# Half of the x product of the top layer moved from the encoders to the head of the last stage

## The chip, the core and the metric

The kernel runs on one core of a Trainium2 chip. The metric is the device time of one execution in microseconds (us), as the median of several runs. The engines named below are TensorE (PE, its weight load PEld), VectorE (DVE), ScalarE (ACT), GpSimd (POOL) and SyncE (SP, which only issues DMAs here).

## The reference, cut to what matters

B is 1024 rows, x has 2048 features, N is 4 tokens, D is 512.

```
enc(W1, b1, g, be, W2, b2): h = gelu(ln(x @ W1.T + b1) * g + be);  return (h @ W2.T + b2)   # 2048 -> 2048 -> 4 x 512
sr, si = enc(er_...), enc(ei_...)                 # two encoders
... complex attention over the 4 tokens, output projection, int_Wr/int_Wi per token -> R, I
f = cos(phase between tokens i and j) * strength  # strength is gathered from tables
sup_r, sup_i = sum over i, j of f * R[j], f * I[j], normalised
amp = |sup @ meas|;  z = gelu(ln(amp @ post_W.T + post_b))
h = concat([z, x], axis=1)                        # 512 + 2048
h = relu(h @ W_top1 + b_top1)                     # W_top1: 2560 x 512
h = relu(h @ W_top2 + b_top2);  y = h @ W_top3
```

The change concerns `x @ W_top1[512:]`, the part of the first top layer that depends on x alone: 1024 x 2048 times 2048 x 512.

## The kernel before, in words

All numbers are f32. There are four stages, each a block of its own: every engine has its own instruction list in a block, engines talk through semaphores, and a block ends when all engines have ended their lists. The order on each engine is the order of the code.

**Encoders** (`encoders`, to about 1535 us of the span). x is held transposed on chip in two halves of 512 rows, as two parts: `act_hi` (rounded to the short f32r format) and `act_lo` (the rest). Weights come in tiles of 128 output features, 1 MB each in two pieces `raw`; ACT makes `w_hi` (L222), POOL `w_lo` (L206), and PE multiplies with three f32r matmuls in place of one f32 matmul: hi*hi, lo*hi, hi*lo (L416 to L418). A tile is 16 slices of features by 3, 48 matmuls of 512 columns. For each half of the rows the tiles come in five runs: R1 (first layer of the first encoder, 16 tiles), I1 (first layer of the second, 16), TX (`x @ W_top1[512:]`, 4 tiles, `XP`), R2 and I2 (second layers, 16 each). Under I1 the layer norm and gelu of the first encoder run on DVE and ACT, and their result (`hid_hi`, `hid_lo`, L368) must be complete before R2. TX tiles go with the bias added (L390) to `stage` and from there to the DRAM scratch `hx_scratch` (L144).

**Attention** and **interaction** (`attention`, `interact`) follow. The interaction works through 8 units (token n, half h), each with an output projection (`wops`) and four tiles of 128 rows (`kps`, L1308 to L1310). For each tile ACT and DVE make z, the unit vector u and a flag f, and SP stores them to `z_scratch`, `u_scratch` and `f_scratch` (L1114, L1124, L1119). At the end SP waits for the last of these stores (L1147 to L1149) before the block can end.

**Last stage** (`finish`, from 2777.04 us). It goes through 8 chunks of 128 rows. For chunk c SP loads `unit`, `flag` and `z` (two buffers each). DVE makes the cosines (`products`, L1608 and L1612; `flags`, L1619 to L1627), ACT and DVE the coefficients (L1518, `sums` L1635) and the products with z (L1642), which PE sums and transposes (`turn_sup`, L1700), multiplies with the measurement weights (`measure`, L1711) and norms (L1721). A round of PE also holds `turn_amp` and `post` of chunk c-1 and `turn_y`, `top1`, `top2`, `top3` of chunk c-2. Here matmuls are plain f32. `top1` adds the x part with one matmul of `hx` by the identity (L1757). SP loads chunk c (from c = 2 on) once `cos_set` says that the cosines of chunk c-2 are done (L1494 and after), and behind everything that stands earlier in its list.

Of the kernel before, what the change touches and what calls it, by code (L numbers as in the profile page):

```python
# [31 lines left out]
P = 128  # L32
B, IN, HID, D, N, H, OUT = 1024, 2048, 2048, 512, 4, 8, 512
HD = D // H
HB = 512
# [5 lines left out]
CREDIT = 2  # L41


def encoders(nc, sems, x_t, enc_w, enc_bias, ln_gb, s_dram, hx_dram):
    L1 = HID // P
    XP = 512 // P
# [7 lines left out]
    with ExitStack() as ctx:  # L54
# [65 lines left out]
        def _(sp):  # L120
# [43 lines left out]
            for h in range(HALVES):  # L164
# [4 lines left out]
                for st in (TX, R2, I2):  # L169
# [12 lines left out]
                    with sp.Fori(1, tiles // 2) as i:  # L182
                        load_tile(h, first + 2 * i)
                        load_tile(h, first + 2 * i + 1)
                        for u in range(2):
                            store(h, st, 2 * i - 2 + u, u)
# [839 lines left out]
LEAST = 1e-34  # L1026


def interact(nc, sems, head, wo_bias, int_w, o_dram, z_dram, u_dram, f_dram):
# [3 lines left out]
    ZB = 3  # L1033

    with ExitStack() as ctx:
# [50 lines left out]
        z_stored = [sem(f"z_stored{b}") for b in range(ZB)]  # L1086
        f_stored = [sem(f"f_stored{b}") for b in range(2)]
        u_stored = sem("u_stored")
# [7 lines left out]
        def _(sp):  # L1096
# [65 lines left out]
        def _(act):  # L1162
# [44 lines left out]
            for k, n, h in units:  # L1207
# [143 lines left out]
def finish(nc, sems, st, meas_w, post_w, post_b, post_gb, top1_w, top2_w, top3_w, top2_b, z_dram, u_dram, f_dram, hx_dram, out):  # L1351
# [9 lines left out]
    with ExitStack() as ctx:  # L1361
# [13 lines left out]
        z = sb("z", [P, 2, 2, N, D])  # L1375
        unit = sb("unit", [P, 2, 2, N, D])
        flag = sb("flag", [P, 2, N, D])
# [9 lines left out]
        y = sb("y", [P, D])  # L1387
# [3 lines left out]
        z_t = sb("z_t", [P, DT, P])  # L1391
# [12 lines left out]
        h1 = sb("h1", [P, T1, P])  # L1404
        h2 = sb("h2", [P, T2, P])
# [7 lines left out]
        z_in = [sem(f"z_in{v}") for v in range(2)]  # L1413
        u_in = [sem(f"u_in{v}") for v in range(2)]
        made = sem("made4")
        meas_in, post_in, top_in, y_stored = sem("meas_in"), sem("post_in"), sem("top_in"), sem("y_stored")
        TOP_IN = 16 * (4 + HALVES * T1)
        part_set = sem("f_part_set")
        part_one = sem("f_part_one")
        part_two = sem("f_part_two")  # L1420
# [91 lines left out]
        def _(act):  # L1512
# [38 lines left out]
            def gelu(c):  # L1551
                if c == 0:
                    act.wait_ge(post_in, 48)
# [332 lines left out]
```

## Time and profile before

| | us |
|---|---|
| median of 3 runs | 3143.75 (3140.13 to 3144.35) |
| the profiled execution itself | 3140.79 |
| its span, first to last instruction | 3139.0 |
| PE busy | 2922.5 (93%) |
| DVE busy | 1458.2 (46%) |
| start of the last stage (first load of SP) | 2777.04 |

The profiled execution took 1.8 us more than its span; sums below are made against its 3140.79 us. A matmul is listed with its own duration, start to end, but matmuls overlap: what a stream of them costs is the distance between starts. In the names of the trace, `out<-in` gives what an instruction writes and reads.

### The profile page before, as it was taken

The page shows a single profiled execution, that of the slowest core. Times are in us where ns is not written, and L with a number is a line of the kernel's source. Part 1 is how long each engine was busy: PE and PEld are TensorE (multiplying, and loading weights), DVE is VectorE, ACT ScalarE, POOL GpSimd, SP SyncE. Part 2 cuts the span into 40 slices and gives each one's busy share as a digit, 9 for nine tenths or more (in the row PEclk, how much of TensorE's full clock was granted, in tenths as well). Part 3 has the DMA queues.
Part 4 walks back from the last instruction along what each step waited for, and adds up shares of the span by engine and source line. Part 5 has one row for each costly group of instructions (what it writes and reads, how often), then busy time and mean ns, then how long its engine had stood idle before and what let it go on. Part 6 is the DMA issues. An engine that isn't in the chain of part 4 may idle for free. (4 is left out here: it accounts for less than half of the span.)

```text
span 3139.0 us, 41878 instructions
## 1 busy us (share of the span) xinstructions
PE 2922.5 (93%) x14880; PEld 2393.5 (76%) x14880; DVE 1458.2 (46%) x1621; ACT 1034.7 (33%) x1319; POOL 819.0 (26%) x346
## 2 busy tenths in 40 slices
PE   8999999999999999999799999999969999936998
PEld 7888788787888878778688888888758778824666
DVE  2135534412114544531244444444457777778970
ACT  3123422412112332332233333333334444412433
POOL 4444444343444444444350000000020011000000
PEclk9999999999999999999899999999979999968999
DMA  4223244544223234444613333333254554374310
GB/s 153 95 94 98 90 134 136 192 137 145 94 95 99 88 101 145 129 147 141 214 55 82 82 103 107 93 94 106 93 170 184 182 203 151 141 291 168 161 63 1
DMA packets 237766, 396.95 MB, mean 126 GB/s; under 512 B 16625, under 2 KB 153841, under 8 KB 227954
## 3 DMA queue, kind: packets, MB, share of 16 engines
q1 hardware_dynamic: 236658, 395.74, 38.4%
q8 instruction: 55, 0.90, 0.1%
q0 software_dynamic: 1024, 0.07, 0.1%
q14 instruction: 29, 0.24, 0.0%
HBM read 284.59 MB, written 111.15 MB: 126 GB/s over the span
## 5 line engine op out<-in xcount | busy, mean ns | idle before, releaser
L206 POOL TENSOR_TENSOR w_lo<-raw,w_hi 128x1024 fp32r<-128x1024 f32 x272 | 674.9, 2481 | 849.9 <-ACT w_hi L222 849.9
L416 PE MATMUL acc<-act_hi,w_hi 128*128 128x512 f32 x1664 | 652.8, 392 | 28.8 <-DVE act_lo L378 14.4
L418 PE MATMUL acc<-act_hi,w_lo 128*128 128x512 f32 x1664 | 649.9, 391 | 0.0
L417 PE MATMUL acc<-act_lo,w_hi 128*128 128x512 f32 x1664 | 649.6, 390 | 0.0
L222 ACT ACTIVATE w_hi<-raw 128x1024 fp32r<-128x1024 f32 x272 | 287.9, 1059 | 947.4 <-PE acc L418 937.1
L416 PEld LDWEIGHTS acc<-act_hi,w_hi 128*128 128x128 f32 x1664 | 313.8, 189 | 100.2 <-DVE act_lo L378 15.8
L417 PEld LDWEIGHTS acc<-act_lo,w_hi 128*128 128x128 f32 x1664 | 313.8, 189 | 65.9 <-issue 1.0
L418 PEld LDWEIGHTS acc<-act_hi,w_lo 128*128 128x128 f32 x1664 | 313.6, 188 | 65.6
L908 PE MATMUL proj<-s_hi,wt_hi 128*128 128x512 f32 x512 | 205.5, 401 | 20.0 <-DMA s_lo<-s_scratch 15.8
L326 DVE TENSOR_SCALAR stage<-acc,bias 128x512 fp32r<-128x512 f32 x64 | 47.8, 746 | 364.6 <-PE acc L418 364.1
L659 POOL TENSOR_TENSOR pt<-w_t,mask 128x2048 f32<-128x2048 f32 x16 | 60.4, 3774 | 599.5 <-DVE w_t L859 599.5
L416 PE MATMUL acc<-hid_hi,w_hi 128*128 128x512 f32 x512 | 201.3, 393 | 6.0 <-POOL w_lo L206 6.0
L909 PE MATMUL proj<-s_lo,wt_hi 128*128 128x512 f32 x512 | 201.2, 393 | 0.0
L910 PE MATMUL proj<-s_hi,wt_lo 128*128 128x512 f32 x512 | 201.1, 393 | 0.0
L418 PE MATMUL acc<-hid_hi,w_lo 128*128 128x512 f32 x512 | 199.3, 389 | 0.0
L417 PE MATMUL acc<-hid_lo,w_hi 128*128 128x512 f32 x512 | 199.2, 389 | 0.0
L313 DVE TENSOR_SCALAR y_r<-acc,bias 128x512 f32 x32 | 24.0, 751 | 285.8 <-PE acc L418 285.8
L1308 PE MATMUL kps<-m_hi,a_hi 128*128 128x512 f32 x384 | 149.4, 389 | 0.0
L1309 PE MATMUL kps<-m_lo,a_hi 128*128 128x512 f32 x384 | 149.4, 389 | 0.0
L1310 PE MATMUL kps<-m_hi,a_lo 128*128 128x512 f32 x384 | 149.4, 389 | 0.0
L908 PEld LDWEIGHTS proj<-s_hi,wt_hi 128*128 128x128 f32 x512 | 97.3, 190 | 43.8 <-issue 19.0
L1308 PE MATMUL wops<-head_o_hi,head_wo_hi 128*128 128x512 f32 x256 | 103.2, 403 | 26.1 <-ACT a_raw L1176 13.5
(196 smaller groups left out, 4664.8 us busy)
## 6 DMA issues: line engine op xcount, KB each, us to landing
raw<-in_enc_w SPq DMA_DIRECT2D x272, 512.0 KB, 3.5
s_scratch<-stage SPq DMA_DIRECT2D x128, 256.0 KB, 4.3
s_hi<-s_scratch SPq DMA_DIRECT2D x16, 1024.0 KB, 4.8
s_lo<-s_scratch SPq DMA_DIRECT2D x16, 1024.0 KB, 6.9
o_scratch<-o_out SPq DMA_DIRECT2D x128, 128.0 KB, 2.4
o_scratch<-o_low SPq DMA_DIRECT2D x128, 128.0 KB, 2.4
head_o_hi<-o_scratch SPq DMA_DIRECT2D x16, 1024.0 KB, 8.3
head_o_lo<-o_scratch SPq DMA_DIRECT2D x16, 1024.0 KB, 10.4
```

The lines of the kernel that those rows point to most:

```text
L206: pool.tensor_tensor(dst, raw[:, u, :], hi.bitcast(F32), ALU.subtract).then_inc(lo_done, 1)
L222: act.activation(dst, raw[:, u, :], ACT.Copy).then_inc(hi_done, 1)
L416: pe.matmul(acc[u][:, :], wh, hi[:, kk, :], start=kk == 0, stop=False)
L417: pe.matmul(acc[u][:, :], wh, lo[:, kk, :], start=False, stop=False)
L418: last = pe.matmul(acc[u][:, :], wl, hi[:, kk, :], start=False, stop=kk == KT - 1)
L659: pool.tensor_tensor(pt[:, :, :].rearrange("p a (n b) -> p (a n) b", b=GB), w_t[:, :].unsqueeze(2).broadcast_to([P, R, GB]), mask[:, :].un ...
L908: pe.matmul(out, a_hi, b_hi, start=first, stop=False)
L909: pe.matmul(out, a_hi, b_lo, start=False, stop=False)
L910: return pe.matmul(out, a_lo, b_hi, start=False, stop=last)
L1308: pe.matmul(out, a_h, b_h, start=first, stop=False)
L1309: pe.matmul(out, a_h, b_l, start=False, stop=False)
L1310: return pe.matmul(out, a_l, b_h, start=False, stop=last)
```

## The change

`XT = 2` of the four TX tiles stay in the encoders. The other two (256 of the 512 output features) are computed in the last stage, before anything else on PE, from x and the weights loaded again from DRAM: eight steps of 256 input features, each with 1 MB of x (both halves) and 256 KB of weights in two buffers. In a step PE runs 2 slices x 2 halves x 2 feature tiles = 8 plain f32 matmuls of 512 columns, into four PSUM banks that the chunks use later (`mea_r`, `mea_i`, `postp`, `zp`). ACT then adds the bias and writes `hx` (`keep_x`), and PE waits for that before the first `measure`.

The buffers `unit`, `flag` and `z` now lie at a fixed place over the interaction's `head` region, whose weights and inputs are used up once the last output projection is done. ACT issues the loads of unit, flag and z of chunk 0 and unit and flag of chunk 1 in the last unit of the interaction. SP no longer waits for the stores at the end of the interaction, but in the last stage, ahead of the loads of chunk 2. On DVE, `products(1)` comes before `sums(0)`. The buffers `y`, `z_t`, `h1` and `h2` now lie in `x_raw`.

```diff
 def encoders(...):
-    XP = 512 // P
+    XP = XT
...
-                    with sp.Fori(1, tiles // 2) as i:
...
+                    if tiles > 2:
+                        with sp.Fori(1, tiles // 2) as i:
...
 def interact(...):     # SP, end of the stage
             store_u(TILES - 1)
-            for b in range(ZB):
-                sp.wait_ge(z_stored[b], 16 * len(range(b, TILES, ZB)))
-            for b in range(2):
-                sp.wait_ge(f_stored[b], 16 * TILES // 2)
-            sp.wait_ge(u_stored, 16 * TILES)
...
                     roots(t + m)
+                    if m == 0 and k + 1 == UNITS:
+                        act.wait_ge(wo_done, 2 * DT * UNITS)
+                        done = BT * (UNITS - 2) + 2
+                        for b in range(ZB):
+                            act.wait_ge(z_stored[b], 16 * len(range(b, done, ZB)))
+                        for b in range(2):
+                            act.wait_ge(f_stored[b], 16 * done // 2)
+                        act.wait_ge(u_stored, 16 * done)
+                        load_unit(act, last_head, u_dram, f_dram, 0)
+                        load_z(act, last_head, z_dram, 0)
+                        load_unit(act, last_head, u_dram, f_dram, 1)
...
 def finish(...):
+        x_raw = sb("x_raw", [P, 2, HALVES, 2, HB])
+        xw_raw = sb("xw_raw", [P, 2, 2, 512 - XT * P])
+        x_acc = [[mea[0], mea[1]], [postp, zp]]
...
-            load_unit(0)
-            load_z(0)
+            def load_step(q):
+                v = q % 2
+                if q >= 2:
+                    sp.wait_ge(x_step_done, q - 1)
+                for h in range(HALVES):
+                    sp.dma_start(x_raw[:, v, h].rearrange("p a b -> p (a b)"), x_t[h, q]).then_inc(x_step_in[v], 16)
+                sp.dma_start(xw_raw[:, v], topx_w[q]).then_inc(x_step_in[v], 16)
+
+            load_step(0)
+            load_step(1)
+            sp.dma_start(x_bias[:, :], topx_b).then_inc(post_in, 16)
+            load_z(sp, last_head, z_dram, 1)
+            load_step(2)
             for r in range(2):
                 sp.dma_start(mw[:, r, :], meas_w[r]).then_inc(meas_in, 16)
-            load_unit(1)
-            load_z(1)
+                load_step(3 + r)
...
+            for q in range(5, STEPS):
+                load_step(q)
...
             for h in range(HALVES):
-                for t in range(T1):
+                for t in range(XT):
...
+            def keep_x():
+                act.wait_ge(post_in, 64)
+                act.wait_ge(x_step_done, STEPS)
+                for h in range(HALVES):
+                    for t in range(T1 - XT):
+                        act.activation(hx[:, h * HB // P:(h + 1) * HB // P, XT + t, :],
+                                       x_acc[h][t][:, :].rearrange("p (c b) -> p c b", b=P), ACT.Identity,
+                                       bias=x_bias[:, t:t + 1]).then_inc(hx_set, 1)
+
             first_coefficients(0)
             first_coefficients(1)
+            keep_x()
...
             products(0)
             flags(0)
+            products(1)
             sums(0)
-            products(1)
             flags(1)
...
             def measure(c, r, x):
+                if c == 0 and r == 0 and x == 0:
+                    pe.wait_ge(hx_set, HALVES * (T1 - XT))
...
+            def x_step(q):
+                v = q % 2
+                pe.wait_ge(x_step_in[v], 48 * (q // 2 + 1))
+                for a in range(2):
+                    for h in range(HALVES):
+                        for t in range(T1 - XT):
+                            last = pe.matmul(x_acc[h][t][:, :], xw_raw[:, v, a, t * P:(t + 1) * P], x_raw[:, v, h, a, :],
+                                             start=q == 0 and a == 0, stop=q == STEPS - 1 and a == 1)
+                last.then_inc(x_step_done, 1)
+
+            for q in range(STEPS):
+                x_step(q)
```

The list of SP at the start of the last stage, before the change (`w` is `w1`, `w2` and `w3`, weights of the top layers):

```order
L1466 DMA unit<-u_scratch 128x4096
L1468 DMA flag<-f_scratch 128x2048
L1473 DMA z<-z_scratch 128x4096
L1479 DMA mw<-in_meas_w 128x2048 x2
L1466 DMA unit<-u_scratch 128x4096
L1468 DMA flag<-f_scratch 128x2048
L1473 DMA z<-z_scratch 128x4096
L1482 DMA pw<-in_post_w 128x2048
```

After the change the same place reads as follows, and further down, behind the last step of x, come the loads of chunk 2:

```order
L1509 DMA x_raw<-in_x_t 128x1024 x2
L1510 DMA xw_raw<-in_topx_w 128x512
L1509 DMA x_raw<-in_x_t 128x1024 x2
L1510 DMA xw_raw<-in_topx_w 128x512
L1514 DMA x_bias<-in_topx_b 128x2
L1059 DMA last_z<-z_scratch 128x4096
```

```order
L1509 DMA x_raw<-in_x_t 128x1024 x2
L1510 DMA xw_raw<-in_topx_w 128x512
L1525 DMA w<-in_top_w 128x2048
L1526 DMA w<-in_top_w 128x1024
L1527 DMA w<-in_top_w 128x2
L1528 DMA b<-in_top_b 128x2
L1532 DMA hx<-hx_scratch 128x4x128 x4
L1051 DMA last_unit<-u_scratch 128x4096
L1053 DMA last_flag<-f_scratch 128x2048
```

The loads of chunk 0 are gone from here, and the loads of chunk 2 now stand behind eight steps, of which the last waits for PE's sixth.

On PE, the last stage began before the change with the first chunk (a row with x16 stands for 16 matmuls of the program):

```order
L1700 MATMUL turn_r<-ident,z 128x128 x16
L1700 MATMUL turn_i<-ident,z 128x128 x16
L1711 MATMUL mea_r<-mw,sup_t 128x512 x8
L1711 MATMUL mea_i<-mw,sup_t 128x512 x8
L1721 MATMUL small<-ones,sup_sq 128x1 x8
```

Now the last four of the 64 matmuls of x stand ahead of it:

```order
L1840 MATMUL mea_r<-x_raw,xw_raw 128x512
L1840 MATMUL mea_i<-x_raw,xw_raw 128x512
L1840 MATMUL postp<-x_raw,xw_raw 128x512
L1840 MATMUL zp<-x_raw,xw_raw 128x512
L1756 MATMUL turn_r<-ident,last_z 128x128 x16
L1756 MATMUL turn_i<-ident,last_z 128x128 x16
L1769 MATMUL mea_r<-mw,sup_t 128x512 x8
```

Nothing of a chunk runs on PE before the 64 are through.

On ACT, in the last unit of the interaction, five loads now stand between the work on its first tile and on its second:

```order
L1227 ACTIVATE root<-sq,least 128x512
L1228 ACTIVATE f_out<-sq,ones 128x512
L1051 DMA last_unit<-u_scratch 128x4096
L1053 DMA last_flag<-f_scratch 128x2048
L1059 DMA last_z<-z_scratch 128x4096
L1051 DMA last_unit<-u_scratch 128x4096
L1053 DMA last_flag<-f_scratch 128x2048
L1215 ACTIVATE z_out<-kps 128x512
```

ACT issued no DMA before.

## Rows read from the trace of the kernel before

**Rows 1.** The page: busy time by engine, TensorE's granted clock in 40 slices.

```profile
PE 2922.5 (93%) x14880; PEld 2393.5 (76%) x14880; DVE 1458.2 (46%) x1621; ACT 1034.7 (33%) x1319; POOL 819.0 (26%) x346
PEclk9999999999999999999899999999979999968999
```

**Rows 2.** Timeline of PE in the encoders: start, duration, engine, line, instruction.

```profile
375.49 0.39 PE L416 MATMUL acc<-act_hi,w_hi 128*128 128x512 f32 x1
375.72 0.39 PE L417 MATMUL acc<-act_lo,w_hi 128*128 128x512 f32 x1
375.94 0.39 PE L418 MATMUL acc<-act_hi,w_lo 128*128 128x512 f32 x1
376.17 0.39 PE L416 MATMUL acc<-act_hi,w_hi 128*128 128x512 f32 x1
```

**Rows 3.** Timeline of DVE around the TX tiles of the first half.

```profile
366.14 2.12 DVE L368 TENSOR_TENSOR hid_lo<-ln_tmp,hid_hi 128x512 f32 x2 [1.69 <-ACT hid_hi L254]
...
378.72 0.75 DVE L390 TENSOR_SCALAR stage<-acc,bias 128x512 f32<-128x512 f32 x1 [7.30 <-PE acc L418]
...
411.17 0.75 DVE L390 TENSOR_SCALAR stage<-acc,bias 128x512 f32<-128x512 f32 x1 [9.94 <-PE acc L418]
```

**Rows 4.** Stretches: length, busy of PE, PEld, DVE, ACT, POOL; clock, DMA share, GB/s.

```profile
380.00:422.00 42.00, 42.00 (x186) 34.74 (x185) 2.25 (x3) 7.49 (x8) 18.67 (x8) 1.00 0.38 115
2744.00:2774.00 30.00, 19.06 (x85) 15.45 (x83) 23.51 (x17) 8.98 (x12) 0.00 (x0) 0.90 0.37 140
2787.00:2837.00 50.00, 9.10 (x64) 8.93 (x64) 44.21 (x36) 4.91 (x7) 0.00 (x0) 0.60 1.02 392
```

**Rows 5.** Waits from 2777 us to the end: who for whom, total, times, longest.

```profile
PE turn_r L1700 <- DVE z L1642: 52.7, 1, 52.7
DVE part L1608 <- DMA flag<-f_scratch: 14.0, 1, 14.0
```

**Rows 6.** Waits of SP from 2700 us on.

```profile
SPq L1149 <- DMA u_scratch<-u_out: 2.4, 1, 2.4
```

**Rows 7.** Timeline of SP around the start of the last stage.

```profile
2773.53 0.51 SPq L1124 DMA_DIRECT2D u_scratch<-u_out  x1
2777.04 0.33 SPq L1466 DMA_DIRECT2D unit<-u_scratch  x1
...
2782.77 8.46 SPq L1485 DMA_DIRECT2D w<-in_top_w  x1
```

**Rows 8.** Timeline of ACT in the last unit of the interaction.

```profile
2743.14 0.71 ACT L1202 ACTIVATE f_out<-sq,ones 128x512 f32<-128x512 f32 x1
2746.78 0.60 ACT L1189 ACTIVATE z_out<-kps 128x512 f32<-128x512 f32 x1 [2.93 <-PE kps L1310]
```

**Rows 9.** The chain of work that ended last: start, duration, what.

```profile
2787.51 3.50 DVE part L1608 x3
...
2804.84 2.94 ACT coef L1518 x4
...
2848.02 3.40 DVE part L1608 x3
...
2903.98 0.64 PE ampp L1729 x4
...
2931.13 1.68 PE small L1721 x16
2932.80 3.68 PE turn_r L1700 x32
2936.48 3.57 PE turn_i L1700 x32
2940.06 0.45 PE ampp L1729 x4
...
2941.27 3.67 PE postp L1738 x8
...
2949.41 6.87 PE mea_r L1711 x16
...
3103.78 1.69 PE small L1721 x16
```

**Rows 10.** Timeline of PE and ACT around the first chunk.

```profile
2815.78 5.52 PE L1700 MATMUL turn_r<-ident,z 128*128 128x128 f32 x32 [52.72 <-DVE z L1642]
2821.14 3.74 PE L1700 MATMUL turn_i<-ident,z 128*128 128x128 f32 x32
...
2837.85 0.57 ACT L1525 ACTIVATE sup_t<-turn_r 128x512 f32<-128x512 f32 x1
...
2839.53 8.96 PE L1711 MATMUL mea_r<-mw,sup_t 128*128 128x512 f32 x16 [14.65 <-ACT sup_t L1527]
```

**Rows 11.** Issues of DMAs: count, KB each, median us from issue to landing.

```profile
u_scratch<-u_out SPq DMA_DIRECT2D x32, 512.0 KB, 3.1
y_i<-in_x_t SPq DMA_DIRECT2D x16, 512.0 KB, 8.0
mw<-in_meas_w SPq DMA_DIRECT2D x2, 1024.0 KB, 17.3
```

More of the change, by code:

```diff
@@ L181, in _ @@
                             load_x(h + 1, q)
-                    with sp.Fori(1, tiles // 2) as i:
[L183 to L186, printed above, removed]
+                    if tiles > 2:
+                        with sp.Fori(1, tiles // 2) as i:
+                            load_tile(h, first + 2 * i)
+                            load_tile(h, first + 2 * i + 1)
+                            for u in range(2):
+                                store(h, st, 2 * i - 2 + u, u)
                     before = st
@@ L1026, with finish_head, sem, load_unit @@
 LEAST = 1e-34
-def interact(nc, sems, head, wo_bias, int_w, o_dram, z_dram, u_dram, f_dram):
+ZB = 3
+Last = namedtuple("Last", "unit flag z u_in z_in z_stored f_stored u_stored")
+def finish_head(nc, sems):
+    at = nc.sbuf_base
+    plane = 4 * D
+    def sem(name):
+        return sems.enter_context(nc.semaphore(name))
+    return Last(
+        unit=nc.alloc_sbuf_tensor_at("last_unit", [P, 2, 2, N, D], F32, offset=at),
+        flag=nc.alloc_sbuf_tensor_at("last_flag", [P, 2, N, D], F32, offset=at + 4 * N * plane),
+        z=nc.alloc_sbuf_tensor_at("last_z", [P, 2, 2, N, D], F32, offset=at + 6 * N * plane),
+        u_in=[sem(f"u_in{v}") for v in range(2)], z_in=[sem(f"z_in{v}") for v in range(2)],
+        z_stored=[sem(f"z_stored{b}") for b in range(ZB)], f_stored=[sem(f"f_stored{b}") for b in range(2)],
+        u_stored=sem("u_stored"))
+def load_unit(engine, last, u_dram, f_dram, c):
+    v = c % 2
+    engine.dma_start(last.unit[:, v].rearrange("p r n d -> p (r n d)"),
+                 u_dram[c].rearrange("p r n d -> p (r n d)")).then_inc(last.u_in[v], 16)
+    engine.dma_start(last.flag[:, v].rearrange("p n d -> p (n d)"),
+                 f_dram[c].rearrange("p n d -> p (n d)")).then_inc(last.u_in[v], 16)
+def load_z(engine, last, z_dram, c):
+    v = c % 2
+    engine.dma_start(last.z[:, v].rearrange("p r n d -> p (r n d)"),
+                 z_dram[c].rearrange("p r n d -> p (r n d)")).then_inc(last.z_in[v], 16)
+def interact(nc, sems, last_head, head, wo_bias, int_w, o_dram, z_dram, u_dram, f_dram):
     UNITS = HALVES * N
@@ L1032, in interact @@
     BT = HB // P
-    ZB = 3
     with ExitStack() as ctx:
@@ L1085, in interact @@
         unit_set = sem("unit_set")
-        z_stored = [sem(f"z_stored{b}") for b in range(ZB)]
-        f_stored = [sem(f"f_stored{b}") for b in range(2)]
-        u_stored = sem("u_stored")
+        z_stored, f_stored, u_stored = last_head.z_stored, last_head.f_stored, last_head.u_stored
         block = ctx.enter_context(nc.Block())
@@ L1373, in wait @@
                 engine.wait_ge(semaphore, count)
-        z = sb("z", [P, 2, 2, N, D])
-        unit = sb("unit", [P, 2, 2, N, D])
-        flag = sb("flag", [P, 2, N, D])
+        sb("heads", [P, 10, N, D])
+        z, unit, flag = last_head.z, last_head.unit, last_head.flag
         cos = sb("cos", [P, 2, 6, D])
@@ L1864, in lay_out @@
         "post_gb": np.stack([columns(rec("post_g")), columns(rec("post_be"))], axis=1),
+        "topx_w": g("W_top1")[OUT:, XT * P:].reshape(KT // 2, 2, P, 512 - XT * P).transpose(0, 2, 1, 3),
+        "topx_b": columns(g("b_top1")[XT * P:]),
         "top1_w": by_row(g("W_top1")[:OUT]),
```

71 lines of the change are left out of this document (35 added, 36 removed).

## The prediction, made before the changed kernel had run

> **What bounds the kernel now.** I read the page first. TensorE is busy for 2922.5 of 3139 us and VectorE for 1458.2 [rows 1], so outside of a few holes only work taken off PE can give time. The slices of the granted clock show two holes, a 7 and a 6 in tenths; the later one is the head of the last stage.
>
> Next the encoders. In the timeline PE starts a matmul every 0.227 us (375.49, 375.72, 375.94, 376.17), although each lasts 0.39 [rows 2]; the cost is the distance. 48 of them make a tile: 10.9 us. DVE empties the four TX tiles between 378.72 and 411.17, three distances, 10.8 us each, and each time it had waited for PE [rows 3]. The stretch 380 to 422 has PE busy for all of its 42 us at full clock (2.4 GHz), POOL for 18.7, DMA at 115 GB/s [rows 4]. So this place is bound by PE alone.
>
> Then the waits of the last stage: PE sat idle for 52.7 us before its first `turn_r`, for DVE; DVE sat 14.0 us for the first flags [rows 5]. The chain that ended last starts on DVE at 2787.51 and stays with DVE and ACT until 2903.98, when PE takes `ampp` of chunk 1; from there on it is PE, and the norm of chunk 2 ends at 2932.8, that of chunk 7 at 3105.5: five rounds of 34.5 us [rows 9]. The last stage is thus set by DVE up to 2903.98 and by PE after. What moves 2903.98 moves the end by as much.
>
> **Encoders: two tiles less per half.** Four tiles go, 4 x 48 x 0.227 = 43.5 us of PE (by DVE's distances 43.3). Does anything late turn up? R2 needs `hid_lo`, complete at 366.14 + 2.12 = 368.3 [rows 3], while R2's first matmul stands behind the TX tiles, near 411. Taken forward by 21.8 it is still some 21 us behind. The weight pipeline is the same for each tile and has cover (POOL 18.7 in 42 [rows 4]). The stores and ACT's and POOL's work of the tiles go too, beside PE. I take **-43.5 us**; from below only a stall of a us or two at the new joint.
>
> **End of the interaction.** SP's wait for the last `u_scratch` store was 2.4 us [rows 6] and goes, so the last stage starts at 2777.04 - 2.4 = 2774.6 [rows 7]; the wait now stands behind 50 us of other work in SP's list. ACT's five loads come after 2743.14 + 0.71, in an idle time of 2.93 us before its next `z_out` [rows 8]. An issue by ACT is nowhere in the trace. By SP's it is 0.33 to 0.51 us, so five are 2.1 and fit; the one long issue of SP, 8.46, came with much outstanding [rows 7] and is the other bound: behind ACT stand `z_out` of the next tile, DVE, and PE's tile after that. I take 0, since five issues do not fill a queue that had taken ten before the long one; kept for the range: +6.
>
> These loads are 8.4 MB (2 x 2048 + 1024 + 2048 + 1024 KB). The stores run at 140 GB/s there; the DMA engines did 392 GB/s over 50 us of plain loading [rows 4]. The 252 GB/s left move 7.7 MB until 2774.6; 0.7 MB spill over. Chunk 0 is long there, so DVE starts at once: 12.6 us before 2787.51.
>
> A store of `u_scratch` lands in 3.1 us [rows 11], and the next is written 8.5 us after; it may take twice as long without a wait. The trace has one queue of loads and stores only. The Trainium skill, "DMA: Bandwidth & Descriptors", Queues, rings and completion order, says that a DMA engine takes turns between queues packet by packet, so that a store of SP would not stand behind all of ACT's 8.4 MB. No row here can show that; if it were otherwise, rival 3 below is the result.
>
> **The 64 matmuls of x.** What does a plain f32 matmul of 512 columns cost? The trace lists `mea_r` x16 in 6.87 us [rows 9], which reads like 0.43 each. But the program has x8 there (the order of PE, above), and likewise x16 `turn_r` where the trace has x32: each f32 matmul leaves two records. So it costs 6.87 / 8 = 0.859 us, 3.8 times the 0.227 of the f32r kind, and a product costs 0.859 in place of 3 x 0.227 = 0.68. The change pays 64 x 0.859 = 55.0 us of PE for the 43.5 it removes; it can win only through the hole.
>
> The Trainium skill, "FP8 and Floating Point Precision", TensorE Precision Notes, has true f32 as four passes through the array. By this rule, a matmul would be 4 x 0.227 = 0.91 and the 64 some 58 us, 3 more than by the row; the trace agrees roughly, as the two records of 0.43 are each two passes of 0.215.
>
> Step 0 needs 0.7 + 1.31 MB: 5.1 us, and 1.8 of latency (a 0.52 MB store lands in 3.1, of which 1.3 is transfer [rows 11]): PE starts at 2781.6. PE is cold then, at half clock; the first `turn_r` took 5.52 against 3.74 for its twin, `mea_r` 8.96 against 6.87 [rows 9, 10], so cold starts cost 2 us. After that PE never waits: a step is 6.87 us of matmul, its load 1.31 MB in 3.3 plus 1.8, issued one step ahead. x ends at 2781.6 + 55.0 + 2 = **2838.6**. `keep_x` (4 ACT instructions of 0.6) lies beside `turn_sup(0)`.
>
> **PE's path to `ampp` of chunk 1.** Chunk 0: turn 7.3 (3.68 + 3.57), ACT's copies 1.7 (2837.85 to 2839.53 [rows 10]), measure 2 x 6.87, norm 1.7: 24.4. Chunk 1: turn 7.3, `ampp` with its copy 1.2, `postp` 3.7, measure 13.7, norm 1.7: 27.6. Then turn of chunk 2, 7.3 [rows 9]. Sum 59.3; PE can be at `ampp` of chunk 1 at 2897.9.
>
> **DVE's path.** DVE starts 12.6 early, and `products(1)` fills the 2.94 us in which it waited for ACT's coefficients at 2804.84 [rows 9]. Its `products(2)`, at 2848.02 before, could begin at 2832.5. But chunk 2 is loaded by SP behind everything. SP issues step 7 once PE's step 5 is done: 2838.6 - 2 x 6.87 = 2824.9. From there to the flags of chunk 2 it is 1.31 (step 7) + 1.57 (w) + 1.05 (hx) + 3.15 MB = 7.1 MB: 18.1 us at 392 GB/s, plus 1.8: **2844.8**. DVE waits 12 us for it; of its head start 3.2 us stay. From `products(2)` to `ampp` of chunk 1 it was 2903.98 - 2848.02 = 56.0 [rows 9]; now 2900.8, later than PE's 2897.9.
>
> **Sum.** The later of both is 2900.8 against 2903.98: **-3.2 us**; behind it the same rounds of PE. 3140.8 - 43.5 - 3.2 = **3094 us**. The profiled execution lies 3.0 under the median of the runs shown, inside their spread of 4, so I do not correct for it.
>
> **Rivals.**
> 1. *Chunk 2 comes later still* (17 in 100). SP's last issues are slow, as that of 8.46 us [rows 7], or hx in short pieces runs below 392 GB/s. Chunk 2 at 2853 in place of 2844.8 costs 8.5: 3102. For it: before, the queue was choked just here. Against: then 14 MB were outstanding, now under 5.
> 2. *One record is one matmul* (4). x takes 27.5 us, the loads become the bound: 21.8 MB from 2774.6 to the flags of chunk 2, 56 us, plus 3.5: 2834; the last stage gains 14: 3083. Against: the order has half as many rows as records.
> 3. *ACT's loads hold up the stores or ACT* (10). A store of u behind 8.4 MB waits 21 us or more, where 8.5 are free; or one issue takes 8.46. Either costs up to 10 in the last unit: 3100 to 3104.
> 4. *Slower than before* (3). The double buffer does not overlap: each step pays its landing and its matmuls in a row. Landing times in the trace are 8.0 us for 512 KB of x, 17.3 for `mw` in a full queue [rows 11]. With 17.3 + 6.87 = 24.2 a step, x ends at 2781.6 + 8 x 24.2 = 2975, PE is at `ampp` of chunk 1 at 3034.5, and the kernel takes 3140.8 - 43.5 + 130.5 = 3228. It decides from 13.3 us a step on, where 2781.6 + 8 x 13.3 + 59.3 lies 43.5 behind 2903.98. Against: step q+2 is issued while step q+1 multiplies.
> 5. *The four tiles' time is not gained* (2): R2 waits for something late. 3140.8 - 3.2 = 3138. Against: 21 us of cover.
>
> The forecast itself has 64 in 100, with a range of its own of 3089 to 3099: 3091 if loads are quicker and PE's 2897.9 sets the end, 3088 without the cold start and the spill, 3099 with chunk 2 some 5 us later. For 8 in 10 I take rivals 1 and 3 in: 3086 to 3106. A measurement of this kernel can tell 0.2%, some 6 us, from no change. Faster by more than that: 95 in 100; within: 2 (rival 5); slower: 3 (rival 4).
>
> **What the changed profile would show.** The evacuations of TX, two per half, and R2's start 21.8 us earlier, without a wait of PE for `hid_lo`; the last stage starting near 2774.6 - 43.5 = 2731.1. DVE's first product right there, no 14.0 us wait. 128 records for the 64 matmuls, 6.87 us per step, end of x near 2795. A wait of DVE of some 12 us at `products(2)` for the flags of chunk 2. `ampp` of chunk 1 near 2857, and five rounds of 34.5 behind it. I am wrong if a step takes under 4 or over 8 us, if DVE does not wait at chunk 2 or does so for over 20 us, or if the last unit of the interaction is longer than before.

## The result, and the profile after

The changed kernel takes 3106.61 us (median of 4 runs, 3106.06 to 3110.99); the kernel before took 3141.99 beside it (4 runs, 3140.13 to 3144.35). The ratio is 0.989, 95% interval 0.988 to 0.991: faster by about 1.1%. Forecast were 3094 us, with 3086 to 3106 as the range. The direction was right; some 47 us were expected and 35 came, which is 0.6 us above the upper end of the range.

The page of the changed kernel: its span, busy time by engine, the granted clock in 40 slices, and the DMA queues (packets, MB, share of the engines' span).

```profile
span 3104.4 us, 41624 instructions
PE 2928.6 (94%) x14816; PEld 2378.5 (77%) x14816; DVE 1454.5 (47%) x1617; ACT 1028.7 (33%) x1315; POOL 800.9 (26%) x338
PEclk9999999999999999999899999999989999989999
...
q1 hardware_dynamic: 235122, 391.55, 38.5%
q10 hardware_dynamic: 720, 8.39, 0.7%
```

Against [rows 1] the hole of 6 at the head of the last stage is an 8 or better: PE has the x matmuls there. A second queue, q10, is new: ACT's five loads, 8.39 MB in 720 packets, 11.7 KB each on average, beside SP's q1 with 1.7 KB.

To see where the difference in span went (3139.0 to 3104.4, 34.6 us), I cut both traces at three marks: the `f_scratch` store of the first tile of the interaction's last unit (2743.88 before, 2702.22 after), SP's first load of the last stage (2777.04 [rows 7], 2740.90 after), and the end. Call the second stretch the last unit, the third the last stage.

| stretch | before | after | difference | forecast |
|---|---|---|---|---|
| up to the last unit | 2743.88 | 2702.22 | -41.7 | -43.5 |
| last unit | 33.16 | 38.68 | +5.5 | -2.4 |
| last stage | 361.96 | 363.50 | +1.5 | -0.8 |
| sum | 3139.0 | 3104.4 | -34.6 | -46.7 |

So 12.1 us are missing: 7.9 in the last unit, 2.3 in the last stage, 1.8 before. The last unit first. These are the writes of `u_out` by DVE in its timeline after the change, one of the unit before and the four of the last unit (start, duration, engine, line, instruction, idle before and what ended it):

```profile
2694.97 1.22 DVE L1309 TENSOR_TENSOR u_out<-z_out,root 128x1024 f32<-128x1024 f32 x1
2705.01 1.23 DVE L1309 TENSOR_TENSOR u_out<-z_out,root 128x1024 f32<-128x1024 f32 x1
2721.42 1.23 DVE L1309 TENSOR_TENSOR u_out<-z_out,root 128x1024 f32<-128x1024 f32 x1 [7.90 <-DMA u_scratch<-u_out]
2729.95 1.22 DVE L1309 TENSOR_TENSOR u_out<-z_out,root 128x1024 f32<-128x1024 f32 x1
2738.48 1.23 DVE L1309 TENSOR_TENSOR u_out<-z_out,root 128x1024 f32<-128x1024 f32 x1
```

Within the unit two distances are 8.5 us, and one is 16.4. There is one buffer `u_out`; its next write waits until its store has landed. The store, issued by SP at 2706.26, is the one that met ACT's loads. SP's and ACT's issues, and how long stores of `u_scratch` took to land over the whole program:

```profile
2706.26 0.51 SPq L1155 DMA_DIRECT2D u_scratch<-u_out  x1
...
2722.67 0.51 SPq L1155 DMA_DIRECT2D u_scratch<-u_out  x1
...
2701.10 0.35 ACTq L1051 DMA_DIRECT2D last_unit<-u_scratch  x1
2701.48 0.45 ACTq L1053 DMA_DIRECT2D last_flag<-f_scratch  x1
2701.96 0.46 ACTq L1059 DMA_DIRECT2D last_z<-z_scratch  x1
2702.46 0.71 ACTq L1051 DMA_DIRECT2D last_unit<-u_scratch  x1
2703.20 0.54 ACTq L1053 DMA_DIRECT2D last_flag<-f_scratch  x1
2705.13 0.60 ACT L1215 ACTIVATE z_out<-kps 128x512 f32<-128x512 f32 x1 [2.93 <-PE kps L1347]
...
DMA to landing us min/median/max: 3.0/3.1/15.1
```

ACT's issues are cheap: 2.5 us together, and over at 2703.74, before the `z_out` at 2705.13 that waits 2.93 us for PE, the same 2.93 as before [rows 8]. But the store landed after 15.1 us in place of the usual 3.1 [rows 11]. The two stores behind it in SP's queue, of `z_scratch` at 2707.58 and of `f_scratch` at 2710.77, took even longer, 20.3 and 17.7 us; nobody waited for these, as their buffers are three and two.

The last stage, in the chain that ended last (start, duration, what) and two rows of DVE's timeline:

```profile
2741.83 5.75 DMA xw_raw<-in_topx_w
2747.62 2.08 PE mea_r L1840 x2
2749.70 1.37 PE mea_i L1840 x2
2751.07 0.86 PE postp L1840 x2
2751.93 0.86 PE zp L1840 x2
...
2770.83 7.27 DMA xw_raw<-in_topx_w
...
2805.88 3.57 PE turn_r L1756 x32
...
2740.95 3.59 DVE L1664 TENSOR_TENSOR part<-last_unit 128x1536 f32<-128x1536 f32 x3 [1.24 <-PEq L1068]
...
2813.57 3.50 DVE L1664 TENSOR_TENSOR part<-last_unit 128x1536 f32<-128x1536 f32 x3 [14.99 <-DMA last_flag<-f_scratch]
```

DVE starts with the stage; its 14.0 us wait for the first flags [rows 5] is gone. Each f32 matmul shows as "x2", two records, and takes 0.86 us. x ends 65.0 us after the stage's start (forecast 64.0). DVE then waits 15.0 us for the flags of chunk 2, which come 72.7 us after the start where 70.2 was forecast; PE takes `ampp` of chunk 1 at 2869.61, 128.7 after the start (forecast 126.2), and is idle 4.38 us before it, for ACT.

### The profile page after: what moved, and what is told of

It is laid out like the page before. It is cut to its first block and busy times, and to the rows that moved or that the text cites. A ratio compares the mean times of both kernels' runs of the same rounds, so it can differ in the third digit from the quotient of the medians.

```text
span 3104.4 us, 41624 instructions
## 1 busy us (share of the span) xinstructions
PE 2928.6 (94%) x14816; PEld 2378.5 (77%) x14816; DVE 1454.5 (47%) x1617; ACT 1028.7 (33%) x1315; POOL 800.9 (26%) x338
## 3 DMA queue, kind: packets, MB, share of 16 engines
q10 hardware_dynamic: 720, 8.39, 0.7%
## 5 line engine op out<-in xcount | busy, mean ns | idle before, releaser
L208 POOL TENSOR_TENSOR w_lo<-raw,w_hi 128x1024 fp32r<-128x1024 f32 x264 | 655.5, 2483 | 828.7 <-ACT w_hi L224 828.7
L418 PE MATMUL acc<-act_hi,w_hi 128*128 128x512 f32 x1600 | 628.6, 393 | 30.4 <-DVE act_lo L380 13.8
L419 PE MATMUL acc<-act_lo,w_hi 128*128 128x512 f32 x1600 | 625.3, 391 | 0.0
L420 PE MATMUL acc<-act_hi,w_lo 128*128 128x512 f32 x1600 | 625.2, 391 | 0.0
L224 ACT ACTIVATE w_hi<-raw 128x1024 fp32r<-128x1024 f32 x264 | 279.4, 1058 | 914.7 <-PE acc L420 902.5
L418 PEld LDWEIGHTS acc<-act_hi,w_hi 128*128 128x128 f32 x1600 | 302.2, 189 | 99.6 <-issue 16.9
L419 PEld LDWEIGHTS acc<-act_lo,w_hi 128*128 128x128 f32 x1600 | 302.2, 189 | 63.3 <-issue 1.0
L420 PEld LDWEIGHTS acc<-act_hi,w_lo 128*128 128x128 f32 x1600 | 302.0, 189 | 63.0
L910 PEld LDWEIGHTS proj<-s_hi,wt_hi 128*128 128x128 f32 x512 | 97.0, 189 | 43.6 <-issue 18.7
L1345 PE MATMUL wops<-head_o_hi,head_wo_hi 128*128 128x512 f32 x256 | 102.9, 402 | 26.0 <-ACT a_raw L1202 13.5
```

The lines of the kernel that those rows point to most:

```text
L208: pool.tensor_tensor(dst, raw[:, u, :], hi.bitcast(F32), ALU.subtract).then_inc(lo_done, 1)
L224: act.activation(dst, raw[:, u, :], ACT.Copy).then_inc(hi_done, 1)
L418: pe.matmul(acc[u][:, :], wh, hi[:, kk, :], start=kk == 0, stop=False)
L419: pe.matmul(acc[u][:, :], wh, lo[:, kk, :], start=False, stop=False)
L420: last = pe.matmul(acc[u][:, :], wl, hi[:, kk, :], start=False, stop=kk == KT - 1)
L910: pe.matmul(out, a_hi, b_hi, start=first, stop=False)
```

## The experiments

"Last unit" and "last stage" below are the stretches of the table; their sum is the tail. The parts ahead of the tail are the same code in all but one. Kernels given without a ratio ran once each.

**The loads back at the head of the stage.** The early loads are undone, and SP waits again for the stores at the end of the interaction (not shown); x stays.

```diff
-                    if m == 0 and k + 1 == UNITS:
-                        ...
-                        load_unit(act, last_head, u_dram, f_dram, 0)
-                        load_z(act, last_head, z_dram, 0)
-                        load_unit(act, last_head, u_dram, f_dram, 1)
...
+            load_unit(sp, last_head, u_dram, f_dram, 0)
             load_step(0)
+            load_z(sp, last_head, z_dram, 0)
             load_step(1)
+            load_unit(sp, last_head, u_dram, f_dram, 1)
```

> The changed kernel with one part undone: the loads of unit, flag and z of chunk 0 and of unit and flag of chunk 1 go back from ACT in the last interaction unit to SP at the head of the last stage (unit and flag 0, step 0 of x, z 0, step 1, unit and flag 1), and SP waits for the stores at the end of the interaction again. I read two intervals: M1, from the f_scratch store of the first tile of the last unit to the first load of the last stage (33.2 us before the change, 38.7 with it), and M2, from there to the end of the span (362.0 before, 363.5 with it). Theory A, ACT's 8.4 MB of loads hold up the u_scratch store on which DVE waited 7.9 us: the wait is gone and M1 is 33.2. M2 grows, since step 0 of x stands behind 3.15 MB and DVE waits some 10 us for its first flags: 371 to 375, total 3109 to 3113. Rival B, the longer last unit has another cause: M1 stays at 38.7.

3113.41 us. The last unit is 33.18, the time of before (33.16): DVE's wait of 7.9 is gone and SP's of 2.4 is back, so ACT's early loads make the 7.9 us. The last stage is 378.99, longer than expected: DVE waits 14.0 us for the first flags again, and x ends only 81.2 us after the start, since its data stands behind the chunks' (PE waits 7.38 us for the third step). Chunk 2 then comes at 88.7.

**The preload alone.** All four TX tiles stay in the encoders, no x in the last stage.

```diff
-XT = 2
+XT = 4
...
-            load_step(0)
-            load_step(1)
-            sp.dma_start(x_bias[:, :], topx_b).then_inc(post_in, 16)
...
-            for q in range(STEPS):
-                x_step(q)
```

> Only the second half of the change: all four TX tiles stay in the encoders (no matmuls of x in the last stage), but the last stage's buffers, ACT's loads in the last unit, SP's moved waits and the order of products(1) are as in the changed kernel. By the sum: M1 38.7 as in the changed kernel (ACT's loads cost 7.9, SP's wait gives 2.4); DVE starts its first product at once instead of 10.5 us after the start and fills 3 us of waiting for ACT, so ampp of chunk 1 comes 111 to 114 us after the start instead of 126.9 and M2 is 346 to 349 instead of 362.0. Total 3141 to 3142 + 5.5 - 14.5: 3131 to 3135. Rival: without the x work PE's head start is lost again because PE is cold or chunk 2 comes late: M2 355 or more, total 3138 or more.

3136.37 us. The last unit is 38.98, with DVE waiting 6.79 and 1.44 us for `u_scratch`: the cost comes with the loads alone. The last stage is 349.21, 12.8 shorter than before. The total is 1.4 us above what was expected: the encoders end at 1542.29, 3.3 later than before with the same code (1539.03); in the changed kernel they end at 1498.01.

The two parts of the change can now be read apart. Loading early alone takes 6.9 us off the tail of before (395.12 to 388.19); x without the early loads adds 17.1 to it (412.17) and takes 43.6 off the encoders. Added they would make 405.2; together they make 402.18, 3 us less. In the kernel without the early loads x stands behind the chunks in SP's queue, which may be part of it; this was not taken apart.

**The same bytes in shorter rows.** The five loads are cut into sixteen, in one kernel over `n` into rows of 4 KB, in the other over columns into rows of 1 KB.

```diff
+        for a in range(0, N, 2):
+            n, d = slice(a, a + 2), slice(0, D)
+            ...
+            for r in range(2):
+                engine.dma_start(dst[:, v, r, n, d], src[c, :, r, n, d]).then_inc(into[v], 16)
```

(The other kernel has `for a in range(0, D, 256)` and `n, d = slice(0, N), slice(a, a + 256)`.)

> The changed kernel with ACT's five loads in the last interaction unit cut into pieces whose rows are 4 KB long instead of 8 and 16 KB (10 more issues; same bytes, same place). Theory A1, the DMA engines take turns between the two queues by packet, and ACT's packets of some 11.7 KB (8.39 MB in 720 packets) win against the stores' rows of 2 KB: with 4 KB rows the u_scratch store that landed in 15.1 us lands in 7 to 10, DVE waits at most 2 us for it, M1 (38.7 now) is 34 to 36, total 3102 to 3104. ACT's ten extra issues can cost up to 3 us of that. Rival A2, it is only the amount of bytes: landing 15, DVE's wait 8, M1 38.7, total 3106 or more.

> As the run with 4 KB pieces, but rows of 1 KB. Theory A1: the stores' rows of 2 KB now have the larger share; landing 4 to 6 us, no wait of DVE, M1 as before the change less the SP wait (31 plus what the extra issues cost ACT, up to 3), total 3099 to 3103; ACT's loads themselves take longer. Rival A2: as with 16 KB rows, landing 15, M1 38.7.

3111.54 and 3119.82 us: both missed what was expected, by some 8 and 17 us. For rows of 4 KB the longest landing of a `u_scratch` store fell from 15.1 to 9.1 us and DVE's wait to 0.8. For 1 KB it was 8.1 in the last unit, not the 4 to 6 expected, and DVE did not wait. The landings of its four stores there:

```profile
DMA to landing us min/median/max: 3.1/3.4/8.1
```

So the landing falls with shorter rows, though not in proportion. That it is the row length alone is not shown: the cut loads are also issued over 12 and 23 us in place of 2.6, so fewer bytes are under way when the store comes. And the time moved to another place, ACT's own issues. ACT's timeline, rows of 4 KB first, then of 1 KB:

```profile
2706.25 3.31 ACTq L1070 DMA_DIRECT2D last_z<-z_scratch  x4
...
2715.14 0.60 ACT L1227 ACTIVATE z_out<-kps 128x512 f32<-128x512 f32 x1 [11.01 <-issue]
```

```profile
2708.37 8.37 ACTq L1070 DMA_DIRECT2D last_z<-z_scratch  x4
...
2725.64 0.60 ACT L1227 ACTIVATE z_out<-kps 128x512 f32<-128x512 f32 x1 [22.17 <-issue]
```

The sixteen issues hold ACT for 11.0 and 22.2 us, and DVE waits for ACT's `z_out` in place of the store. The last unit is 39.2 and 49.7. This is the second half of rival 3 ("or one issue takes 8.46"), in another form, sixteen issues in a row; the five uncut loads avoid it.

**The loads in SP's queue.** The same five loads at the same point, issued by SP among the stores.

```diff
+                    if m == 0 and k + 1 == UNITS:
+                        sp.wait_ge(wo_done, 2 * DT * UNITS)
+                        ...
+                        load_unit(sp, last_head, u_dram, f_dram, 0)
+                        load_z(sp, last_head, z_dram, 0)
+                        load_unit(sp, last_head, u_dram, f_dram, 1)
```

> The changed kernel with the same five uncut loads at the same place, but issued by SP, on the queue of the stores, instead of by ACT. If one queue is worked off in order, the u_scratch store of the first tile stands behind all 8.4 MB: landing 19 to 22 us, DVE's wait 12 to 14, M1 43 to 45, total 3111 to 3113. If the queue does not matter (rival A2, bytes alone), landing 15 and M1 38.7 as with ACT.

3113.61 us, the last unit 45.79, each a little above what was expected. DVE's timeline and the landings of the `u_scratch` stores:

```profile
2726.12 1.23 DVE L1309 TENSOR_TENSOR u_out<-z_out,root 128x1024 f32<-128x1024 f32 x1 [15.01 <-DMA u_scratch<-u_out]
...
DMA to landing us min/median/max: 3.0/3.1/22.1
```

Behind 8.4 MB in its own queue the store takes 22.1 us, the "21 us or more" of rival 3; beside them in another queue 15.1. In the changed kernel it lands at 2721.4. All of ACT's loads were issued before it, and the last two land after it. Times to landing of ACT's two loads of `last_unit` (8.9 and 21.7, so at 2710.0 and 2724.2) and of its two of `last_flag` (2713.1 and 2727.6):

```profile
DMA to landing us min/median/max: 8.9/15.3/21.7
...
DMA to landing us min/median/max: 11.6/18.0/24.4
```

The Trainium skill, "DMA: Bandwidth & Descriptors", Queues, rings and completion order, has the DMA engines take turns between queues packet by packet. The traces agree: the store does not stand behind all of the 8.4 MB, and shorter rows on the other queue go with a shorter landing (9.1).

Such turns would also give the size, if one row is one turn, which no trace here shows. An estimate: the `f_scratch` store at 2702.22 has 128 rows of 2 KB and the `u_scratch` store behind it 256, so 8 and 16 for each of 16 engines, and ahead of each goes one row of ACT's loads: 8 of `last_unit` (16 KB), 8 of `last_flag` (8 KB), 8 of `last_z` (16 KB). These are 8 x (18 + 10 + 18) = 368 KB per engine, at 392 GB/s over 16 engines [rows 4] 15.4 us; with the forecast's 1.8 us of latency the store lands at 2719.4, where 2721.4 was measured. For the shorter rows the same way of counting gives 5.8 us (4 KB) and 3.8 (1 KB) for the `u_scratch` store alone, where 9.1 and 8.1 were measured. What adds these 3 to 4 us is open.

**A second `u_out`.** In the last unit two buffers alternate, so that no write waits for the store just before it.

```diff
+        u_spare = maps[:, 2, 0:2 * D].rearrange("p (r d) -> p r d", r=2)
+        def u_at(t):
+            return u_spare if t >= LAST and t % 2 == 0 else u_out[:, :, :]
...
-                wait(dve, u_stored, 16 * t)
+                if t < LAST + 2:
+                    if t != LAST:
+                        wait(dve, u_stored, 16 * min(t, LAST))
+                else:
+                    dve.wait_ge(u_last[t % 2], 16 * N + 16)
```

> The changed kernel with a second buffer for u in the last interaction unit (tiles 28 and 30 go to a part of the head region that is free by then), nothing else moved. Theory A: what ACT's loads cost is DVE's wait for the landing of one u_scratch store before it may write u_out again; with two buffers the store may land late (15 us as before) and DVE does not wait: M1 (33.2 before the change, 38.7 with it) is 31 to 32.5, of which up to 1.3 is the next thing late, the f_scratch store of the same tile. M2 stays near 363.5, perhaps 1 to 2 more, since more of ACT's loads is left when the last stage starts. Rival: another wait takes its place (z_out or f_out buffers) and M1 stays above 36.

3103.55 us. The landings are as long as before the edit (14.9 for the same store, 15.7 for the next), but DVE does not wait for them in the last unit; ACT now waits for the flags' buffer, the next one that is reused. The longest landing, and ACT's wait:

```profile
DMA to landing us min/median/max: 3.0/3.1/15.7
...
ACT root L1234 <- DMA f_scratch<-f_out: 3.6, 1, 3.6
```

The last unit falls from 38.68 to 33.62 and misses the 31 to 32.5 expected; the kernel with both remedies below, without those 3.6 us, reaches 31.11. So the cost isn't the traffic as such: it is a buffer that is written again before a slow store has landed. This settles the main point. The last stage is 1.5 us longer here (364.98).

**The loads spread over three tiles.** Chunk 0's `u` and flags behind the first tile, its z behind the second, chunk 1 behind the third.

```diff
+                        if m == 0:
+                            ...
+                            load_unit(act, last_head, u_dram, f_dram, 0)
+                        elif m == 1:
+                            load_z(act, last_head, z_dram, 0)
+                        else:
+                            load_unit(act, last_head, u_dram, f_dram, 1)
```

> The changed kernel with ACT's five loads spread over the last unit: unit and flag 0 after the first tile, z 0 after the second, unit and flag 1 after the third, uncut. Theory A: a store now meets at most 3.15 MB of loads, of which half has run when it is issued; the u_scratch store lands in 4 to 8 us, DVE waits under 1 us, M1 30.8 to 32 (38.7 now), M2 363.5 to 365.5, total near 3100. Rival: any load of ACT's kept ahead of stores costs the same, M1 36 or more.

3102.92 us. It missed: the last unit is 37.19 in place of 31 to 32, as its rival had it (36 or more). DVE's timeline and the landings:

```profile
2717.60 1.22 DVE L1312 TENSOR_TENSOR u_out<-z_out,root 128x1024 f32<-128x1024 f32 x1 [6.30 <-DMA u_scratch<-u_out]
...
DMA to landing us min/median/max: 3.0/3.1/13.5
```

The store that took 13.5 us was issued at 2704.04. It met more than the 3.15 MB that were expected: `last_unit` and `last_flag`, issued from 2698.89 on, landed only at 2708.0 and 2711.9, and `last_z` followed at 2707.20, before the store was through. So the loads weren't spread far enough for it, and what a store beside a third of the bytes takes is seen only further on: the one at 2727.38, beside chunk 1's 3.15 MB, took 7.3 us. That the total is 3.3 us under the profiled run of the changed kernel says little: 2.8 of them are the encoders (below).

**Chunk 2 earlier, behind x's sixth step or behind its last.**

```diff
             for q in range(5, STEPS):
                 load_step(q)
+                if q == 5:
+                    sp.wait_ge(cos_set, 1)
+                    load_unit(sp, last_head, u_dram, f_dram, 2)
```

> The changed kernel with one move in SP's list of the last stage: unit and flag of chunk 2 are loaded right behind step 5 of x instead of behind step 7, the top weights and hx. Theory C, DVE's 15.0 us wait for the flags of chunk 2 sets ampp of chunk 1 (128.7 us after the stage's start) only over PE's own path of 124.2 (x ends 64.9 after the start, and 59.3 of chunk work behind it): DVE's wait is gone, products of chunk 2 start 57 to 60 after the stage's start instead of 72.6, ampp comes at 124 to 125, M2 is 359 to 360 (363.5 now). Rival, DVE's path is the only one: M2 falls by 12 to 15. Second rival, the loads of x are held up by the 3.15 MB: PE waits at step 6, M2 above 362.

3103.66 us. DVE has chunk 2 at 57.6 us, without a wait, and the end doesn't move: 363.30 against 363.50. Now x is late. PE's first matmuls of a step in its timeline, ahead of them a wait for their data:

```profile
2783.67 1.13 PE L1844 MATMUL mea_r<-x_raw,xw_raw 128*128 128x512 f32 x2 [0.65 <-DMA xw_raw<-in_topx_w]
2794.23 1.13 PE L1844 MATMUL mea_r<-x_raw,xw_raw 128*128 128x512 f32 x2 [3.43 <-DMA xw_raw<-in_topx_w]
```

x ends at 69.5 in place of 65.0, and `ampp` of chunk 1 stands at 129.5 behind it. With the load behind the last step, ahead of the weights and `hx`:

```diff
             for q in range(5, STEPS):
                 load_step(q)
+            ...
+            sp.wait_ge(cos_set, 1)
+            load_unit(sp, last_head, u_dram, f_dram, 2)
             sp.dma_start(w1[:, :], top1_w).then_inc(top_in, 16)
```

> The changed kernel with unit and flag of chunk 2 loaded right behind step 7 of x, ahead of the top weights and hx (in the run with chunk 2 behind step 5 DVE's wait went, but the steps of x waited 4 us for data and M2 stayed at 363.3). Theory C: 2.6 MB and SP's 6.1 us of issuing hx no longer stand before it; x is not disturbed, turn_r starts 64.8 after the stage's start as in the changed kernel, products of chunk 2 at 62 to 66 instead of 72.7, ampp of chunk 1 at 124 to 125 (PE's own path) instead of 128.7, M2 359 to 360 (363.5), M1 38.7. Rival: the last stage is not sensitive to chunk 2 at all, M2 363 again.

3103.31 us, the last stage 360.13 (3.4 less). DVE has chunk 2 at 66.4, and PE, with x through at 66.4 as well, takes `ampp` of chunk 1 at 126.5. That is 60.1 behind x's end, where the forecast's PE path has 59.3: this kernel is bound by PE's path, the changed one by DVE's. The two lay 3 us apart in the forecast too, so more than this there isn't to be had in this place.

Of the 3.4 us only 2.2 are the earlier `ampp` (126.5 for 128.7). The rest comes behind it, and there TensorE's clock differs. Before this `ampp` PE was idle for 4.38 us in the changed kernel and for 0.55 here; the 5 us that follow, the changed kernel first (fields as in [rows 4]):

```profile
2869.61:2874.61 5.00, 5.00 (x14) 2.80 (x15) 4.93 (x8) 3.98 (x8) 0.00 (x0) 0.66 1.01 433
...
2867.84:2872.84 5.00, 4.66 (x17) 2.54 (x18) 4.93 (x8) 4.30 (x9) 0.00 (x0) 1.00 0.94 334
```

At a granted 0.66 in place of 1.00, 5 us of work at full clock lose up to 1.7. In the kernel with the second `u_out` the same place had 0.50 for 5 us and 0.87 for 5 more, and it is behind this place that its last stage is longer.

**Both remedies together.** Two buffers of `u`, four of the flags in the last unit, and chunk 2 right behind x; a further kernel spreads the loads as well.

```diff
+        f_spare = maps[:, 2, 2 * D:4 * D].rearrange("p (b d) -> p b d", b=2)
+        def f_at(t):
+            return f_spare[:, t % 2, :] if LAST <= t < LAST + 2 else f_out[:, t % 2, :]
...
-                wait(act, f_stored[t % 2], 16 * (t // 2))
+                if t < LAST + 2:
+                    wait(act, f_stored[t % 2], 16 * (t // 2))
...
+            sp.wait_ge(cos_set, 1)
+            load_unit(sp, last_head, u_dram, f_dram, 2)
```

> Everything that the runs point to: the changed kernel with two u buffers and four f buffers in the last interaction unit (in the run with two u buffers, ACT's wait of 3.6 us for an f_scratch store took the place of DVE's), and unit and flag of chunk 2 right behind step 7 of x. If nothing else waits for the late stores, M1 is 30.8 to 31.5 (38.7 in the changed kernel) and M2 359 to 361 (363.5), total 3106.6 - 7.5 - 3.5 = 3096, give or take the 2 us by which the encoders of identical kernels differ. Rival: the z_out buffers (their store landed in 21 us) become the wait, M1 33 to 35, total 3099.

> As the run before it (two u buffers, four f buffers, chunk 2 behind step 7), with ACT's loads also spread over the three tiles. If the z_out wait remains without the spread, it goes here, since a store then meets 2.1 to 3.1 MB at most: M1 30.8 to 31.3. M2 359 to 362: unit and flag 1 land later, which DVE needs 17.5 us after the start. Rival: no difference in M1 to the run without the spread.

The first takes 3096.76 us (median of 5 runs, 3091.09 to 3097.15), ratio to before 0.985, interval 0.984 to 0.986; this beats both kernels, by 9.9 us the changed one. Its last unit is 31.11, its last stage 361.12: with the wait on `f_out` gone and that on `u_out` down to 0.3, the last unit is 2.05 under before's, close to the 2.4 of the forecast. The last stage is 1.0 us longer than with the moved load alone, and x is through 1.1 us later there (67.5 for 66.4). DVE loses 3.7 us of its head start again at the head of the stage, where it waits for the last stores before its products (the spare buffers lie where these write). The 0.3, and that wait:

```profile
DVE u_out L1326 <- DMA u_scratch<-u_out: 0.3, 1, 0.3
...
2737.93 3.50 DVE L1686 TENSOR_TENSOR part<-last_unit 128x1536 f32<-128x1536 f32 x3 [4.95 <-DMA f_scratch<-f_out]
```

The second ran at 3093.53, but its tail is the same (30.82 and 361.51, together 392.33 against 392.23): spreading the loads adds nothing once the buffers are there. The 3.2 us are in the encoders.

## Why the prediction was right or wrong

The step that failed is the 0 put for ACT's early loads; it is the largest of three gaps (7.9 in the last unit, 2.3 at chunk 2, 1.8 before). By how little the median lies above the range is chance: the same encoder code alone differs by up to 4 us between traces. That the step was wrong is not.

- **Encoders, -43.5: right in mechanism and, within the noise of a run, in size.** DVE's first `mean` behind the TX tiles, at 422.80 before, has its counterpart 21.87 us earlier, at 400.93; the TX evacuations are two, and no wait for `hid_lo` appears. That row of before, and DVE's timeline after:

```profile
422.80 0.69 DVE L335 COPY mean<-stat 128x512 f32<-128x512 f32 x1 [10.88 <-PE stat L422]
...
366.04 2.12 DVE L370 TENSOR_TENSOR hid_lo<-ln_tmp,hid_hi 128x512 f32 x2 [1.69 <-ACT hid_hi L256]
...
378.43 0.75 DVE L392 TENSOR_SCALAR stage<-acc,bias 128x512 f32<-128x512 f32 x1 [7.11 <-PE acc L420]
389.18 0.75 DVE L392 TENSOR_SCALAR stage<-acc,bias 128x512 f32<-128x512 f32 x1 [10.00 <-PE acc L420]
400.93 0.69 DVE L337 COPY mean<-stat 128x512 f32<-128x512 f32 x1 [11.00 <-PE stat L424]
```

  The encoders end 41.0 us earlier (1539.03 to 1498.01). The eleven kernels with the same encoder code end them between 1495.3 and 1499.3, on average at 1497.1; the two with all four tiles at 1539.03 and 1542.29. The difference of the averages is 43.6, though two traces are few. Of the gap between 41.0 and 43.5, 1.5 us are a dip of the clock that the profiled run of before lacks (last section); the remaining us is open.

- **ACT's five loads cost nothing ("I take 0"): wrong, the step that failed.** Of its two halves the issues were right (2.5 us, and ACT was not late). The stores were not: "it may take twice as long without a wait" is true, and it took nearly five times as long, 15.1 us. This was rival 3, given 10 in 100, with its place (the last unit) and its price (up to 10 us, measured 7.9 of wait). The 0 leaned on the stores having their own queue and on some 250 GB/s to spare. But not standing behind 8.4 MB is not the same as landing on time: if each 2 KB row of the store waits for one row of 16 KB, its 16 rows per engine alone take 16 x 18 KB at 24.5 GB/s, 12 us by estimate, more than the cover of 8.5. The numbers for that were at hand. Undoing the preload, a second buffer, and the loads in SP's queue each moved the wait as this reading demands; only how the DMA engines stretch the store stays in part open.

- **The wait of SP for the last store, -2.4: right.** From the last `u_scratch` issue to the stage's start it is 1.17 us after the change (2739.73 to 2740.90), 3.51 before [rows 7]. With the buffers in place the last unit is 31.11 against 33.16.

- **x, one f32 matmul = 0.859 us: right**, and rival 2 (one record, one matmul) is out: 128 records for 64 matmuls, steps of 6.87 us, except for one wait of 1.32 us for the data of step 4 (counted from 0). First matmul 6.7 us after the stage's start, forecast 7.0; the end at 65.0, forecast 64.0. Rival 4 (no overlap) is out by the same rows.

- **DVE's path sets `ampp` of chunk 1: right, its date 2.5 us off.** From `products(2)` to that `ampp` are 56.0 us, as before. The term mis-sized is chunk 2's arrival, 72.7 for 70.2. The four issues of `hx` took 6.13 us of SP's time, and SP's issue of chunk 2 came at 2801.88, behind them:

```profile
2795.50 6.13 SPq L1532 DMA_DIRECT2D hx<-hx_scratch  x4
2801.88 0.79 SPq L1051 DMA_DIRECT2D last_unit<-u_scratch  x1
```

  A milder rival 1, and the moved load takes it back (66.4). With the 7.9 of rival 3 and the encoders' 1.8 this is the whole miss. The forecast price of a full delay there was 8.5 us (8.2 by its own dates); 2.3 of the total are here.

- **Rival 5** (the tiles' time isn't gained) and "slower than before" are out by the first lines of the table.

The forecast's own signs of failure worked: "or if the last unit of the interaction is longer than before" is what came true.

## What to carry to other kernels

When loads are moved beside running stores, look at who writes a store's buffer next, not at the bandwidth left: a store of 0.5 MB that lands in 3 us may take 15 to 22 us beside or behind 8 MB of loads. Either give each such buffer a second one for that stretch, or budget the wait. And when one of two near-equal paths is shortened (here DVE's, 3 us behind PE's), only the distance between them is to be gained, here 2.2 us, and 1.1 more by the clock.

## What was not expected of the hardware

Loads with rows of 8 and 16 KB on another queue stretched a store from 3.1 to 15.1 us; with rows of 4 KB it was 9.1, with 1 KB 8.1 (these loads were also issued more slowly), and in the loads' own queue 22.1.

Five issues in a row cost ACT 0.35 to 0.71 us each; sixteen held it for 11.0 us with rows of 4 KB, and for 22.2 with rows of 1 KB.

The same encoder code ends up to 4 us apart from run to run. Two stretches of the changed kernel and of the one with spread loads (length, busy of PE, PEld, DVE, ACT, POOL, then granted clock, DMA share, GB/s), the changed kernel first:

```profile
750.00:760.00 10.00, 6.24 (x16) 4.20 (x15) 8.70 (x8) 8.63 (x9) 2.95 (x2) 0.69 0.53 159
...
1310.00:1320.00 10.00, 7.96 (x30) 6.17 (x29) 4.77 (x6) 5.65 (x8) 4.78 (x2) 0.85 0.27 66
```

```profile
750.00:760.00 10.00, 6.24 (x21) 4.25 (x20) 8.59 (x8) 8.63 (x9) 3.06 (x2) 0.83 0.51 159
...
1310.00:1320.00 10.00, 7.91 (x36) 6.22 (x35) 4.20 (x5) 4.59 (x7) 4.79 (x2) 1.00 0.30 83
```

The kernel before has the counterpart of the second place at 1350, at full clock:

```profile
1350.00:1360.00 10.00, 7.97 (x36) 6.31 (x35) 6.73 (x10) 7.35 (x10) 4.02 (x2) 1.00 0.31 105
```

PE is equally busy in the two runs, 6.24 and about 7.9 of 10 us; before the first place it had been busy for 10 us without a pause, before the second for 8.63 of 10. The changed kernel's run was granted 1.2 GHz, the lower of the two levels, for longer: (0.83 - 0.69) x 10 = 1.4 us and (1.00 - 0.85) x 10 = 1.5 us. By rows of DVE behind these places the two runs are 1.4 and 1.5 us further apart, which makes the 2.8. What decides it is open. So differences of 3 to 4 us between two single runs of this kernel are no finding; the stretches of the tail are.
